# Graph attention on eight cores: engine orders for paired heads, Wv in free logit tiles, and the shift by the maximum on VectorE throughout

**Profiler page.** One profiled execution on the slowest core, in us unless ns is written; L12 is line 12 of the kernel. 1 busy time (PEld: TensorE's weight loads), 2 busy tenths in 40 slices (PEclk: granted clock), 3 DMA queues, 4 the chain that ended last, 5 costly groups with the idle time before them and its releaser, 6 DMA issues.

```text
span 440.2 us, 5691 instructions; the slowest of 8 cores (432.2 to 440.2 us)
## 1 busy us (share of the span) xinstructions
PE 403.1 (92%) x1780; PEld 328.8 (75%) x1780; DVE 295.4 (67%) x287; ACT 165.6 (38%) x189; POOL 220.2 (50%) x119
## 2 busy tenths in 40 slices
PE   7999999698999997999998997999999998599993
PEld 7777788476887876788787886788788786488873
DVE  2679787467658488555848578464757658787734
ACT  4532231434241533415150525405242423655620
POOL 0698233579373528426546346454737232477510
PEclk9999999879999997999999999799999999899998
DMA  7900212200000011001000002011000000001000
GB/s 223 311 16 9 88 48 86 83 0 1 0 2 0 0 49 48 26 1 25 0 0 1 0 14 83 1 25 25 0 1 0 1 1 1 23 1 26 0 1 25
DMA packets 4780, 13.73 MB, mean 31 GB/s; under 512 B 528, under 2 KB 784, under 8 KB 4752
## 3 DMA queue, kind: packets, MB, share of 16 engines
q1 hardware_dynamic: 4608, 13.11, 9.7%
q10 hardware_dynamic: 144, 0.26, 0.2%
HBM read 13.11 MB, written 0.26 MB: 30 GB/s over the span
## 4 chain that ended last, share of the span: by engine, by line
PE 61%; DVE 12%; issue 10%; ACT 6%; DMA 5%; POOL 4%; DVEq 1%; ACTq 0%; POOLq 0%; SPq 0%
PE ps_o L376 15%; PE ps_ring L319 11%; PE ps_ring L367 8%; PE ps_ring L345 6%; PE ps_ring L324 5%; PE ps_ring L371 5%; DVE logits L924 3%; PE ps_ring L290 3%; PE ps_ring L349 3%; DVE keymax L938 3%; PE ps_o L454 2%; DMA staging<-wv 2%; POOL wv_lo L784 2%; DVE p_sum L984 2%; ACT logits L633 2%
## 5 line engine op out<-in xcount | busy, mean ns | idle before, releaser
L821 POOL TENSOR_TENSOR p_sum<-p_sum,logits 128x512 f32<-128x512 f32 x24 | 31.1, 1294 | 79.5 <-ACT logits L633 79.5
L959 DVE TENSOR_TENSOR p_lo<-logits,p_hi 128x1024 fp32r<-128x1024 f32 x32 | 44.0, 1374 | 38.5 <-ACT p_hi L639 38.5
L650 ACT ACTIVATE z_hi<-ps_ring 128x1024 fp32r<-128x1024 f32 (+1 forms) x35 | 29.1, 853 | 107.4 <-PE ps_ring L371 107.4
L806 POOL TENSOR_TENSOR logits<-logits,maxes 128x1024 f32<-128x1024 f32 x24 | 64.0, 2683 | 2.7 <-ACT maxes L626 2.7
L908 DVE TENSOR_TENSOR qk_lo<-ps_ring,qk_hi 128x1024 fp32r<-128x1024 f32 (+1 forms) x34 | 34.6, 1032 | 39.7 <-ACT qk_hi L618 39.7
L938 DVE TENSOR_TENSOR keymax<-keymax,logits 128x512 f32<-128x512 f32 x48 | 54.5, 1134 | 6.6 <-DVE logits L924 4.2
L823 POOL TENSOR_TENSOR p_sum<-p_sum,logits 128x512 f32<-128x512 f32 x24 | 50.0, 2084 | 3.4
L618 ACT ACTIVATE qk_hi<-ps_ring 128x1024 fp32r<-128x1024 f32 (+1 forms) x34 | 29.1, 874 | 56.3 <-PE ps_ring L324 56.3
L367 PE MATMUL ps_ring<-p_hi,xa_hi 128*128 128x512 f32 x128 | 41.6, 406 | 9.3 <-DVE logits L924 5.5
L924 DVE TENSOR_TENSOR logits<-ps_ring,bias 128x1024 f32<-128x1024 f32 (+1 forms) x39 | 39.4, 1026 | 14.5 <-PE ps_ring L349 14.2
L633 ACT ACTIVATE logits<-logits 128x1024 f32<-128x1024 f32 x32 | 33.8, 1057 | 32.8 <-DVE logits L954 18.6
(11 more groups left out here) (153 smaller groups left out, 745.9 us busy)
## 6 DMA issues: line engine op xcount, KB each, us to landing
staging<-x_t SPq DMA_DIRECT2D x4, 512.0 KB, 5.4
bias<-adj_t SPq DMA_DIRECT2D x4, 512.0 KB, 13.6
wo_raw<-wout SPq DMA_DIRECT2D x8, 256.0 KB, 2.7
staging<-wv SPq DMA_DIRECT2D x4, 512.0 KB, 3.4
staging<-x_n SPq DMA_DIRECT2D x4, 512.0 KB, 3.4
logits<-wk_t SPq DMA_DIRECT2D x3, 512.0 KB, 9.0
logits<-wk_t SPq DMA_DIRECT2D x2, 256.0 KB, 4.1
wo_raw<-wq_t ACTq DMA_DIRECT2D x1, 256.0 KB, 4.1
```

The costliest lines, as they stand in the source:

```text
L806: pool.tensor_tensor(tile, tile, maxes[h][:, :].unsqueeze(1).to_broadcast([P, WIDE // R, R]), ALU.subtract).then_inc(shifted, 1)
L959: dve.tensor_tensor(p_lo[h][:, :, :].rearrange("p s e -> p (s e)"), logits_of(i, h)[:, :], p_hi[h][:, :, :].rearrange("p s e -> p (s e)"), ...
```

**Timings so far.**

| | before |
|---|---|
| time, median of 3 runs | 439.7 us (438.79 to 442.44) |
| the profiled execution | 441.71 us, span of its slowest core 440.2 us |
| spans of the eight cores | 432.2 to 440.2 us |
| TensorE busy | 403.1 us, 92% of the span |
| VectorE busy | 295.4 us, 67% |
| ScalarE busy | 165.6 us, 38% |
| GpSimd busy | 220.2 us, 50% |
| mean granted TensorE clock, slowest core | 0.967 |

**Reference program.**

```python
# x 2048x256, adj 2048x2048 (float32), 8 heads of 256 rows: reshape(h, n, d) cuts the rows
q = (x @ Wq).reshape(h, n, d); k = (x @ Wk).reshape(h, n, d); v = (x @ Wv).reshape(h, n, d)
a = jnp.einsum('hnd,hmd->hnm', q, k) * d ** (-0.5)
a = a + adj + adj
a = jnp.where(adj == 0.0, -1000000.0, a)
a = jax.nn.softmax(a, axis=-1)
a = jnp.where(adj == 0.0, 0.0, a)
out = jnp.einsum('hnm,hmd->hnd', a, v).transpose(1, 0, 2).reshape(n, h * d)
return _layernorm(x + out @ Wout)
```

**Patch.** The shift of all tiles goes to VectorE. The four pieces of Wv are loaded into four logit tiles that are free at the start, and no longer one after the other through the staging tile. GpSimd and VectorE count the sums per head, and VectorE takes half of the sums of the last three items. The lists of ScalarE, GpSimd and VectorE are written anew: the last `z` cut of an item moves to the front of the next round, shift and exponential stand ahead of the cut of `q`, and x is cut behind it at a change of pair. TensorE's list stays as it is in the rounds in the middle; it changes around the first `z` and in the last round. The core of the diff:

```diff
@@ load of Wv (SyncE), cuts of Wv (ScalarE, GpSimd) @@
-            sp.dma_start(staging[:, :], wv[c]).then_inc(wv_in, 16)
+            sp.wait_ge(wk_lo_ready, c + 2)
+            sp.dma_start(wv_raw[c][:, :], wv[c]).then_inc(wv_in[c], 16)
...
@@ TensorE @@
-        stage_z(0, 0)
         stage_q(CP + 1, 1)
+        stage_z(0, 0)
         stage_z(0, 1)
...
-        for g in range(CP + 2, ITEMS):
+        for g in range(CP + 2, ITEMS - 1):
...
-        stage_o(BY_DVE - 1, 0)
+        g, i = ITEMS - 1, BY_DVE - 1
+        stage_q(g, 0)
+        stage_o(i - 1, 0)
+        stage_q(g, 1)
+        stage_o(i - 1, 1)
+        stage_s(g, 0)
+        stage_z(i, 0)
+        transpose_keymax(LAST, 0)
+        stage_z(i, 1)
+        spread_maxes(LAST, 0)
+        stage_s(g, 1)
+        stage_o(i, 0)
+        stage_o_high(i, 1)
+        transpose_keymax(LAST, 1)
+        stage_o_low(i, 1)
         spread_maxes(LAST, 1)
-        stage_o(BY_DVE - 1, 1)
+        stage_z(BY_DVE, 0)
         sum_probs(LAST - 1)
-        stage_z(BY_DVE, 0)
...
-        sum_probs(LAST)
         stage_last_o(0)
         stage_last_o(1)
+        sum_probs(LAST)
@@ ScalarE, rounds in the middle @@
+            if c == 0:
+                copy_maxes(p - 1, 0)
+            cut_z(i - 1, 1)
             if c == 0:
+                cut_q(g, 0)
+                copy_maxes(p - 1, 1)
+                exps(i, 0)
+                cut_p(i, 0)
+                exps(i, 1)
+                cut_p(i, 1)
+                cut_q(g, 1)
                 cut_xn(p - 1)
-            cut_q(g, 0)
-            if c == 0:
-                copy_maxes(p - 1, 1)
-            if c == 1 and p > 1:
-                cut_wo(p - 1, 0)
-            exps(i, 0)
-            cut_p(i, 0)
-            cut_q(g, 1)
-            exps(i, 1)
-            cut_p(i, 1)
-            if c == 0:
                 cut_o(p - 2)
                 cut_wo(p - 2, 1)
+            else:
+                if c == 1 and p > 1:
+                    cut_wo(p - 1, 0)
+                exps(i, 0)
+                cut_p(i, 0)
+                cut_q(g, 0)
+                exps(i, 1)
+                cut_p(i, 1)
+                cut_q(g, 1)
...
             cut_z(i, 0)
-            if c == CP - 1:
-                copy_maxes(p, 0)
-            cut_z(i, 1)
@@ GpSimd, rounds in the middle @@
-            if c == 0:
-                cut_xn(p - 1)
-            shift(i, 0)
-            shift(i, 1)
...
             sum_probs(i, 0)
             sum_probs(i, 1)
             if c == 0:
+                cut_xn(p - 1)
@@ VectorE, rounds in the middle @@
             if c == 0:
-                join_sums(p - 2)
+                reduce_maxes(p - 1, 1)
+            cut_z(i - 1, 1)
+            shift(i, 0)
+            if c:
+                shift(i, 1)
             cut_q(g, 0)
-            cut_p(i, 0)
             if c == 0:
+                shift(i, 1)
                 invert_sums(p - 2)
                 make_weights(p - 2)
             cut_q(g, 1)
-            cut_p(i, 1)
+            cut_p(i, 0)
             if c == 0:
                 cut_o(p - 2)
+            cut_p(i, 1)
+            if c == CP - 1:
+                join_sums(p - 1)
...
             cut_z(i, 0)
-            if c == CP - 1:
-                reduce_maxes(p, 1)
-            cut_z(i, 1)
```

More of the change, by code:

```diff
@@ L80, in build_program @@
     wk_raw = [raw[:, :].rearrange("p (k t e) -> p k t e", k=2, t=T) for raw in logits[LOGITS - CP:]]
+    wv_raw = logits[LOGITS - CP:]
     wk_hi, wk_lo = ([cut[:, :, :].rearrange("p k (t e) -> p k t e", t=T) for cut in cuts] for cuts in (p_hi, p_lo))
@@ L89, in build_program @@
     wq_in, wk_in = sem("wq_in"), [sem(f"wk_in{piece}") for piece in range(CP + 1)]
-    adj_in, wv_in = [sem(f"adj_in{c}") for c in range(CP)], sem("wv_in")
+    adj_in, wv_in = [sem(f"adj_in{c}") for c in range(CP)], [sem(f"wv_in{c}") for c in range(CP)]
     xt_in, xn_in, wo_in, res_in = sem("xt_in"), sem("xn_in"), sem("wo_in"), sem("res_in")
@@ L105, in build_program @@
         sem("keymax_ps"), sem("rowmax_ready"), sem("maxes_ps"), sem("maxes_ready"))
-    shifted, last_shifted, exp_ready, summed = sem("shifted"), sem("last_shifted"), sem("exp_ready"), sem("summed")
+    shifted, exp_ready = sem("shifted"), sem("exp_ready")
+    summed = [sem(f"summed{h}") for h in range(2)]
     p_hi_ready, p_lo_ready = sem("p_hi_ready"), sem("p_lo_ready")
@@ L129, in fill_numbers @@
             order += [("q", r, 0), ("s", r - 1, 0), ("q", r, 1), ("s", r - 1, 1)]
-        order += [("s", CP, 0), ("s", CP, 1), ("q", CP + 1, 0), ("z", 0, 0), ("q", CP + 1, 1), ("z", 0, 1)]
+        order += [("s", CP, 0), ("s", CP, 1), ("q", CP + 1, 0), ("q", CP + 1, 1), ("z", 0, 0), ("z", 0, 1)]
         order += [("s", CP + 1, 0), ("s", CP + 1, 1), ("z", 1, 0), ("z", 1, 1)]
-        for g in range(CP + 2, ITEMS):
+        for g in range(CP + 2, ITEMS - 1):
             order += [("q", g, 0), ("q", g, 1), ("s", g, 0), ("s", g, 1), ("z", g - Z_LAG, 0), ("z", g - Z_LAG, 1)]
+        g = ITEMS - 1
+        order += [("q", g, 0), ("q", g, 1), ("s", g, 0), ("z", g - Z_LAG, 0), ("z", g - Z_LAG, 1), ("s", g, 1)]
         for i in range(BY_DVE, ITEMS):
@@ L196, in logits_of, with sums_after, maxes_after @@
         return logits[tile_no(i, h) % LOGITS]
-    def sums_after(i, h):
+    def sums_after(i):
         p, c = divmod(i, CP)
-        return p * 2 * (2 * CP - 1) + (h + 1 if c == 0 else 2 + (c - 1) * 4 + 2 * (h + 1))
+        return p * (2 * CP - 1) + 2 * c + 1
+    def maxes_after(i):
+        p, c = divmod(i, CP)
+        return p * STEPS + 2 * c + (2 if c == CP - 1 else 1)
     block = ctx.enter_context(nc.Block())
@@ L240, in _ @@
         load_wo(0)
+        for c in range(CP):
+            load_wv(c)
         sp.wait_ge(xt_lo_ready, 2)
[L242 to L246, removed]
         load_xn(0)
@@ L377, in o_product, with stage_o_high @@
                              z_of(i)[b][:, e, k, :, :], **kw)
-        def stage_o(i, k):
+        def stage_o_high(i, k):
             p, c = divmod(i, CP)
@@ L389, in stage_o, with stage_o_low @@
                         o_product(i, k, t, a, 0, e, start=c == k == a == e == 0, stop=False)
+        def stage_o_low(i, k):
+            c = i % CP
             pe.wait_ge(evicted, fill("z", i, 1) + 1)
@@ L394, in stage_o @@
             done.then_inc(o_ps, 1)
+        def stage_o(i, k):
+            stage_o_high(i, k)
+            stage_o_low(i, k)
         def stage_last_o(t):
@@ L509, in _ @@
         spread_maxes(0, 1)
+        stage_q(CP + 1, 1)
         stage_z(0, 0)
-        stage_q(CP + 1, 1)
         stage_z(0, 1)
@@ L578, in cut_wv @@
         def cut_wv(c):
-            act.wait_ge(wv_in, 16 * (c + 1))
-            act.activation(wv_hi[:, c, :, :].rearrange("p t e -> p (t e)"), staging[:, :],
+            act.wait_ge(wv_in[c], 16)
+            act.activation(wv_hi[:, c, :, :].rearrange("p t e -> p (t e)"), wv_raw[c][:, :],
                            ACT.Copy).then_inc(wv_hi_ready, 1)
@@ L628, in exps @@
         def exps(i, h):
[L629 to L632, removed]
+            act.wait_ge(shifted, tile_no(i, h) + 1)
             act.activation(logits_of(i, h)[:, :], logits_of(i, h)[:, :], ACT.Exp, scale=2.0).then_inc(exp_ready, 1)
@@ L684, in _ @@
             cut_q(r, 0)
[L685 to L689, removed]
             if r == 1:
                 cut_xt(1)
[L692 to L695, removed]
+            elif r < CP:
+                cut_wv(2 * (r - 2))
+            cut_q(r, 1)
+            if 1 < r < CP:
+                cut_wv(2 * (r - 2) + 1)
+        copy_maxes(0, 0)
         cut_xn(0)
-        copy_maxes(0, 0)
         exps(0, 0)
@@ L701, in _ @@
         cut_q(CP + 1, 0)
-        cut_z(0, 0)
+        cut_q(CP + 1, 1)
         exps(0, 1)
         cut_p(0, 1)
-        cut_q(CP + 1, 1)
+        cut_z(0, 0)
         exps(1, 0)
@@ L711, in _ @@
         cut_z(1, 0)
-        cut_z(1, 1)
-        for g in range(CP + 2, ITEMS):
+        for g in range(CP + 2, ITEMS - 1):
             p, c = divmod(g, CP)
@@ L716, in _ @@
             if c == 0:
-                cut_xn(p - 1)
-            cut_q(g, 0)
-            if c == 0:
-                copy_maxes(p - 1, 1)
-            if c == 1 and p > 1:
-                cut_wo(p - 1, 0)
-            exps(i, 0)
-            cut_p(i, 0)
-            cut_q(g, 1)
-            exps(i, 1)
-            cut_p(i, 1)
-            if c == 0:
+                copy_maxes(p - 1, 0)
[8 more added lines that the diff above has]
+                cut_q(g, 1)
+                cut_xn(p - 1)
                 cut_o(p - 2)
                 cut_wo(p - 2, 1)
-            if c == CP - 1 and p < LAST:
+            else:
[8 more added lines that the diff above has]
+            if c == CP - 1:
                 cut_xt(p + 1)
             cut_z(i, 0)
-            if c == CP - 1:
-                copy_maxes(p, 0)
-            cut_z(i, 1)
+        g, i = ITEMS - 1, BY_DVE - 1
+        cut_z(i - 1, 1)
+        exps(i, 0)
+        cut_p(i, 0)
+        cut_q(g, 0)
```

(103 more changed lines are left out.)

**After the run.** New time over old: 0.9546, so faster.

The changed kernel takes 421.1 us as a median, against 441.07 us of the kernel before measured beside it. The ratio is 0.9546, with a 95% interval of 0.9481 to 0.9611: 4.5% faster.

The account below looks back on a forecast made before the run. TensorE was taken to bound the kernel. Of 17 us idle and 12 us low clock, less 8 us ordinary idle, about 21 us were winnable; two thirds, 14 us, off 439.7 gave about 426 us, between 413 and 440.

Parts of the forecast that it names:

- 21 us of winnable time: Stretches where TensorE stalls or clocks lower: 17 us idle plus 12 us clock, less 8 us ordinary idle; two thirds should go.
- TensorE bounds the kernel, and the gain is its idle time and its low clock: TensorE, busy 47.81 of 50 us from 200 to 250 us, limits; gain only where it stalls or runs at lower clock.
- Idle time at the rate of the undisturbed stretch: The 4.4% TensorE idle rate of 200 to 250 us, applied to the disturbed stretches: 8 of their 17 us idle.
- the chain from the maxima over shift and exponential to `z`: At changes of pair, TensorE waits for row maxima, shift, exponential and cut; the first shift would come 1.5 us earlier.
- The moved shifts add 29 to 55 us to VectorE: The 24 shifts moved from GpSimd cost VectorE 29 to 55 us and take 64 us from GpSimd; VectorE has room.
- The median of 2.31 us for a shift on VectorE: VectorE's median time for one shift, against 1.22 us undisturbed and GpSimd's mean of 2.68 us.
- The 5 to 9 us per 50 us: Extra VectorE work from the moved shifts in each 50 us, which would leave VectorE under TensorE.
- The rewritten last round fills the idle time of 350 to 400 us: In the last round, the reordered lists would fill TensorE's idle time from 350 to 400 us; no separate gain given.
- The rival: ScalarE cuts the query behind the exponentials and delays the logits: Logits 1.3 us late in ten rounds (13 us), only 7 us won: 446 us; slower by over 1% had chance 0.13.

**Why the prediction was right, and where its reasons were not.**

The main cause of the gain: GpSimd's shifts no longer fall on VectorE's joins (of a tile's maxima with the running ones, and of the two halves of the sums). Before, in a round like the one at 211 us, the pair of shifts (about 5 us) stood on two joins of maxima, which then took 4.36 in place of 1.49 us; at a change of pair GpSimd's cut of x and first shift stood on the join of the sums, which took 5.02 in place of 0.75 us. TensorE waited 5.5 and 5.2 us in all for what stood behind them, and after its waits of 2.2 and 2.3 us for the sums its clock fell to 0.50, the lower of its two levels (1.2 of 2.4 GHz). With all 24 shifts still on GpSimd, one wait that keeps them off the joins of maxima, together with one call that takes the join of the sums ahead of GpSimd's operations, brought 15 of the 20 us (441.45 to 426.11 us). The Trainium skill, page "SBUF — State Buffer", section "SBUF: two separate sides", states that VectorE and GpSimd share a pair of SBUF ports under a lock that is held for a whole instruction, that a VectorE operation with two SBUF inputs needs it against a GpSimd operation that reads SBUF, and that the loser blocks fully. The trace agrees: the joins (two SBUF inputs) end about 0.55 us after the shifts beside them in the round at 211 us, and the bias additions (one input from PSUM) take 1.22 us in every kernel.

- **The number.** 426 us was forecast, between 413 and 440 us, and faster with a chance of 0.70; it is 421.1 us, 20 us less than before, where 14 us were expected. That it came out so near is in part luck: its 21 us of winnable time held some 6 us from 350 to 400 us, which did not come, and left out the ordinary rounds, where one added wait alone brought 7.4 us.
- **TensorE bounds the kernel, and the gain is its idle time and its low clock.** Right: the span of the slowest core shrank by 20.7 us, of which 11.2 are idle time (37.1 to 25.9 us) and 9.5 busy time (403.1 to 393.6 us) for the same 1780 matmuls, where the lower clock shows.
- **Idle time at the rate of the undisturbed stretch would stay: 8 us, which left 21 us to win.** This term made the sum too small. The 2.2 us of idle time from 200 to 250 us were not a floor but the same holding; they went to zero. With one added wait, which keeps GpSimd's shifts off the joins of the ordinary rounds, the kernel before became 1.6% faster (434.0 us).
- **What holds TensorE at a change of pair is the chain from the maxima over shift and exponential to `z`.** Right at the first pair, where TensorE waited 3.52 us for the high cut of the probabilities behind exponential and shift, and the clock fell to 0.50. Wrong at the next two changes of pair, where the longest wait was that of the sums' product, 2.2 and 2.3 us behind the join of the sums. With that join moved ahead of GpSimd's operations, on top of the added wait, the kernel took 426.1 us. At the first pair that kernel still waited 3.52 us; when item 5's second bias addition ended it was 2.6 us ahead of the kernel before, and the one with the old lists and the shift on VectorE, which waited 2.50 us, was 6.8 us ahead. How these 4 us divide between a shorter shift and a VectorE that is not held was not taken apart.
- **The moved shifts add 29 to 55 us to VectorE.** The shifts did grow from 17.6 to 45.9 us of its time, by 28.3 us, the low end, but its busy time is the same (295.4 and 295.7 us), because much of what was counted as busy before was waiting for GpSimd: the joins of maxima alone fell from 54.5 to 37.1 us. The median of 2.31 us for a shift on VectorE, read as a price, held such waiting (1.22 us is the shortest). The 5 to 9 us per 50 us that the prediction made of it should have read 5.7 to 10.8, since the 24 shifts run within some 256 us.
- **The rewritten last round fills the idle time of 350 to 400 us.** Wrong: from the end of item 14's bias additions to the last `z` cut of item 12 the kernel before takes 49.1 us and the changed one 49.8 us (from the medians of the cores). TensorE now waits there for the join of the last maxima, 4.0 us in two waits, and its clock is 0.83 in the tens of microseconds from 340 and 350 us.
- **The rival: ScalarE cuts the query behind the exponentials and delays the logits.** It did not come: after the change TensorE's table of waits has none for a high cut of the query, and its waits for a low cut of it (1.5 and 0.5 us) end at 52 and 88 us, ahead of the ten rounds.
- **What each part of the change is worth.** With the shift alone on VectorE and all lists old, the kernel took 420.4 us, the same ratio as the whole change; with everything but the moved shift, 422.8 us. The parts do not add up: either alone takes the shifts away from the joins of maxima (1.13 us in the mean before, 0.79 and 0.85 us in these two). The new loads of Wv and the new last round are missing from the kernel with the shift alone moved, so no gain of theirs shows. With a useless subtraction of the same size put where GpSimd's shifts had been, the changed kernel took 434.2 us, so it is GpSimd's time beside VectorE's operations that costs, not what it computes.

**What to carry to other kernels.**

When an operation on VectorE shows two lengths, look at what GpSimd did at that moment: time that counts as busy can be waiting for the other engine. What matters is then not how slow the GpSimd operation is but which VectorE operation stands beside it, and whether TensorE waits behind that one; a wait or a moved call that puts GpSimd's work beside VectorE operations that read PSUM, or that have slack, can bring much of what moving the work brings (15 of 20 us here). And when two parts of a change each bring the whole gain alone, look for what both take away.

**What the runs showed of the hardware.**

- A VectorE operation with both inputs in SBUF that is due while a GpSimd operation of that kind runs ends only after it: 128 x 256 joins of 0.42 us took up to 2.58 us. Bias additions that read PSUM ran at 1.22 us beside GpSimd's subtractions too (at 157.46 us before, with a cut of x from 157.83 us); of the 200 full ones on the eight cores none took over 1.23 us.
- GpSimd is lengthened as well: its second half of a sum took 2084 ns in the mean before and 1432 ns after.
- Idle times of TensorE of about 1.7 us were twice followed by the full clock (they end at 171.5 and 265.5 us in the changed kernel) and once by 0.83 over the next slice of 10 us (338.8 us), so the length of one gap alone did not tell what it costs.
